# A recurrent kernel whose input products change from split float16 to float32, with its opening loads, late product groups and one VectorE operation placed anew

### What is the reference?

```python
# layer 0: an LSTM
xW = jnp.einsum('ntd,dg->ntg', x, Wx) + b
def step(carry, xw_t):
    prev_h, prev_c = carry
    a = xw_t + prev_h @ Wh
    i, f, o = (jax.nn.sigmoid(a[:, k * H:(k + 1) * H]) for k in range(3))
    g = jnp.tanh(a[:, 3 * H:])
    next_c = f * prev_c + i * g
    next_h = o * jnp.tanh(next_c)
    return (next_h, next_c), next_h

# layer 1: a GRU whose state passes through another layer after every 4th step
def step(h, inp):
    x_t, prop = inp
    comb = jnp.concatenate([x_t, h], axis=-1)
    z = jax.nn.sigmoid(comb @ Wz + bz)
    r = jax.nn.sigmoid(comb @ Wr + br)
    comb2 = jnp.concatenate([x_t, r * h], axis=-1)
    h_cand = jnp.tanh(comb2 @ Wh + bh)
    h_new = (1.0 - z) * h + z * h_cand
    h_next = jnp.where(prop, jnp.tanh(h_new @ Wp + bp), h_new)
    return h_next, h_new

x = x + lstm(x); out = x + gru(x)
```

### What does the change do?

- The wide products take the float32 weights and the float32 `x` as they are loaded: one float32 matmul for each tile in place of four float16 ones. The scaling of `x` and of the input weights ahead of them, and the split into halves, are gone; `x` is scaled block by block after its last group (`scale_block`).
- The first part of `x` is half as large and its load and that of the first weight piece come first on SyncE's queue; the other parts of `x`, the state weights and five of the seven GRU weight pieces are loaded from ScalarE's queue.
- 13 groups come before step 0, 37 beside steps 0 to 16, and 14 late, one in each of the steps 17 to 30; the one of step 17 stands ahead of the wait for the GRU's weights.
- The scaled update gate (`gru_zc`) is computed ahead of the candidate's sum instead of behind it.
- The kept sums of a step come back in four transfers of 32 partitions each.
- The last propagated state is no longer made; the closing comparison takes the gate values themselves.

The diff without the declarations and without the general form:

```diff
--- before.py
+++ after.py
@@ -20,12 +20,13 @@
 GRU_WARM = 24
 LSTM_ROUGH = 24
 GRU_ROUGH = 14
-X_CHUNKS = 4
 CHUNK = 4
 RING = 2 * CHUNK
 COLS = N * SEGS
 KEPT = 4 * COLS
 KEPT_RING = CHUNK
+
+BACK_PARTS = 4
 HALVES = (slice(0, N // 2), slice(N // 2, N))
 WHOLE = (slice(0, N),)
 
@@ -55,40 +55,34 @@
 WIDE_COLS = BLOCK * SEGS
 
 
-
-FIRST_CHUNK = 1
-FIRST_BLOCKS = (0, 1, 14, 15)
-SPLIT_ORDER = FIRST_BLOCKS + tuple(range(2, 14))
+X_PARTS = ((24, 8), (32, 16), (48, 16), (0, 16), (16, 8))
 
 GROUPS = [(s, k) for k in range(4) for s in (0, 1)] + [(s, k) for s in range(2, BLOCKS) for k in range(4)]
 
-FRONT = 52
+FRONT = 50
 WIDE_BANKS = (4, 5, 6)
-HEAD_GROUPS = 12
-LATE_STEPS = (17, 18, 19, 21, 22, 23, 25, 26, 27, 29, 30, 31)
+HEAD_GROUPS = 13
+LATE_STEPS = tuple(range(17, 31))
 STAGES = 4
 
 
 
-X_FIRST, STATES, GRU_WEIGHTS = 0, 5, 10
-SCALES = 11
-
-
-def x_weights(k): return 1 + k
-def h_weights(k): return 6 + k
-
-SPREAD_AFTER = {3: 0, 4: 2, 5: 6, 6: 7, 7: 8, 8: 9, 9: 10}
+STATES, GRU_WEIGHTS, SCALES = 0, 5, 6
+
+
+def h_weights(k): return 1 + k
+def x_weights(k): return SCALES + k
+
+SPREAD_AFTER = {0: 7, 1: 8, 2: 9, 3: 10, 4: 11}
+H_HIGH_AFTER = {9: 0, 10: 1, 11: 2, 12: 3}
+
+GRU_LOADS_AFTER = 6
...
-
-X_STEPS = {0: 3, 1: 0, 2: FIRST_CHUNK}
-LATE_SPLITS = {19: 14, 22: 15}
-X_ORDER = (2, 3, 0)
-
...
-        def parts_of(s):
-
-            front = 4 * s < FRONT
-            return (front_parts if front else late_parts)[:, s % 2]
+        def first_row(s):
+
+            return (L - LSTM_WARM + s * BLOCK) % L
+
+        def blocks_at(i):
+
+            def scaled_at(s):
+                return max([(s + 1) // 2] + [n for n in range(STEPS) if last_group(s) in groups_at(n)])
+
+            return [s for s in range(BLOCKS) if scaled_at(s) == i]
@@ -418,33 +408,27 @@
             eng.sem_clear(go[name])
 
 
+        def load_x(eng, c):
+            first, count = X_PARTS[c]
+            eng.dma_start(xs[:, first:first + count].rearrange("p l n s -> p (l n s)"),
+                          x[:, first * COLS:(first + count) * COLS]).then_inc(loaded_x[c], 16)
+
+        def load(eng, i):
+            eng.dma_start(arena[:, raw_slot(i), :], weights[:, i * PIECE:(i + 1) * PIECE]).then_inc(loaded[i], 16)
+
         @block.sync
         def _(sp):
+            load_x(sp, 0)
+            load(sp, 0)
             sp.dma_start(h0_raw[:], h0).then_inc(loaded_small, 16)
             sp.dma_start(bias_raw[:], biases).then_inc(loaded_small, 16)
-            chunk = L // X_CHUNKS
-
-            def load_x(c):
-                sp.dma_start(xs[:, c * chunk:(c + 1) * chunk].rearrange("p l n s -> p (l n s)"),
-                             x[:, c * chunk * COLS:(c + 1) * chunk * COLS]).then_inc(loaded_x[c], 16)
-
-            def load(i):
-                sp.dma_start(arena[:, raw_slot(i), :], weights[:, i * PIECE:(i + 1) * PIECE]).then_inc(loaded[i], 16)
-
-            load_x(FIRST_CHUNK)
-            for k in range(4):
-                load(k)
-            for c in X_ORDER:
-                load_x(c)
-            for k in range(4):
-                load(4 + k)
-            load(LSTM_PIECES + 6)
-
+            for k in range(1, 4):
+                load(sp, k)
...
 
             def store_group(q):
                 s, k = GROUPS[q]
-                first = SPLIT_ORDER[s] * BLOCK
+                first = s * BLOCK
                 sp.wait_ge(wide_taken, q + 1)
                 sp.dma_start(by_step[:, first:first + BLOCK, k, :],
                              staged[:, stage(q)].rearrange("p t n s -> p t (n s)")).then_inc(stored[stage(q)], 16)
@@ -452,22 +436,20 @@
             def bring_back(i):
                 n = i % L
                 for q, (s, k) in enumerate(GROUPS):
-                    if SPLIT_ORDER[s] == n // BLOCK and i < L:
+                    if s == n // BLOCK and i < L:
                         sp.wait_ge(stored[stage(q)], 16 * stage_uses(q))
-                if i >= KEPT_RING:
-                    sp.wait_ge(gate_sum, 4 * (i - KEPT_RING + 1))
-                sp.dma_start(kept_at(i).rearrange("p g n s -> p (g n s)"),
-                             kept_store[:, n * KEPT:(n + 1) * KEPT]).then_inc(x_back[i % KEPT_RING], 16)
+                for part_of_rows in range(BACK_PARTS):
+                    if i >= KEPT_RING:
+                        sp.wait_ge(gate_sum, 4 * (i - KEPT_RING + 1) + part_of_rows)
+                    rows = slice(part_of_rows * P // BACK_PARTS, (part_of_rows + 1) * P // BACK_PARTS)
+                    sp.dma_start(kept_at(i)[rows].rearrange("p g n s -> p (g n s)"),
+                                 kept_store[rows, n * KEPT:(n + 1) * KEPT]).then_inc(x_back[i % KEPT_RING], 16)
 
             for q in range(7):
                 store_group(q)
             for i in range(3):
                 bring_back(i)
-            store_group(7)
-            for j in range(4):
-                sp.wait_ge(wx_low, j + 1)
-                load(LSTM_PIECES + j)
-            for q in range(8, HEAD_GROUPS):
+            for q in range(7, HEAD_GROUPS):
                 store_group(q)
             for i in range(STEPS + 1):
                 if i + 3 < LSTM_STEPS:
@@ -560,9 +542,9 @@
             def lstm_wide(q):
 
                 s, k = GROUPS[q]
-                pe.wait_ge(wide_ready, s + 1)
+                pe.wait_ge(loaded_x[next(c for c, (row, count) in enumerate(X_PARTS) if row <= first_row(s) < row + count)], 16)
                 if q < 8:
-                    pe.wait_ge(wx_low, k + 1)
+                    pe.wait_ge(loaded[lstm_x(LSTM_ORDER[k])], 16)
                 if q < FRONT:
                     if q >= len(WIDE_BANKS):
                         pe.wait_ge(wide_taken, q - len(WIDE_BANKS) + 1)
@@ -572,12 +554,9 @@
                     pe.wait_ge(wide_taken, q)
                 for m in range(N):
                     for n in range(N):
-                        for w in range(2):
-                            for part_of_x in range(2):
-                                ins = mm(ps[:, wide_bank(q), m * WIDE_COLS:(m + 1) * WIDE_COLS],
-                                         part(lstm_x(LSTM_ORDER[k]), w)[:, n * D + m * P:n * D + (m + 1) * P],
-                                         parts_of(s)[:, n, part_of_x, :], start=m == n == w == part_of_x == 0,
-                                         stop=m == n == N - 1 and w == part_of_x == 1)
+                        ins = mm(ps[:, wide_bank(q), m * WIDE_COLS:(m + 1) * WIDE_COLS],
+                                 arena[:, lstm_x(LSTM_ORDER[k]), n * D + m * P:n * D + (m + 1) * P],
+                                 xs[:, first_row(s):first_row(s) + BLOCK, n, :], start=m == n == 0, stop=m == n == N - 1)
                 ins.then_inc(wide_mm, 1)
 
@@ -631,8 +610,6 @@
                 fast_product(gru_bank(P_), gru_h(P_), g_parts, True, True, gru_rough(g)).then_inc(p_mm, 1)
 
             pe.wait_ge(identity_made, 1)
-            for n in range(min(SPREAD_AFTER)):
-                max_spread(n)
             for q in range(HEAD_GROUPS):
                 lstm_wide(q)
                 for n, behind in SPREAD_AFTER.items():
@@ -653,6 +630,7 @@
                 for _ in lstm_at(i):
                     lstm_h_products(i, (2, 3))
                 if i == GRU_LATE:
+                    lstm_late(i)
                     pe.wait_ge(wg_low, GRU_PIECES)
                     pe.wait_ge(gru_bias, 1)
                 for g in gru_at(i):
@@ -662,7 +640,8 @@
                 for g in gru_at(i):
                     gru_x_products(g, (Z_, C_))
                     gru_rz(g)
-                lstm_late(i)
+                if i > GRU_LATE:
+                    lstm_late(i)
...
 
                 s, k = GROUPS[q]
                 g = LSTM_ORDER[k]
-                own = int(SPLIT_ORDER[s] not in FIRST_BLOCKS)
                 act.wait_ge(wide_mm, q + 1)
                 if stage_uses(q) > 1:
                     act.wait_ge(stored[stage(q)], 16 * (stage_uses(q) - 1))
@@ -778,37 +754,35 @@
                     ins = nc.scalar.activation(
                         staged[:, stage(q), :, m, :],
                         ps[:, wide_bank(q), m * WIDE_COLS:(m + 1) * WIDE_COLS].rearrange("p (t s) -> p t s", t=BLOCK),
-                        ACT.Identity, scale=x_sum_back[:, own, k:k + 1], bias=bias_raw[:, g * N + m:g * N + m + 1])
+                        ACT.Identity, bias=bias_raw[:, g * N + m:g * N + m + 1])
                 ins.then_inc(wide_taken, 1)
 
-            def scale_x(c, scale):
-                x_chunk = xs[:, c * chunk:(c + 1) * chunk]
-                nc.scalar.activation(x_chunk, x_chunk, ACT.Identity, scale=scale).then_inc(x_scaled, 1)
+            def scale_block(s):
+
+                act.wait_ge(state_scaled, 1)
+                act.wait_ge(wide_mm, last_group(s) + 1)
+                block_of_x = xs[:, first_row(s):first_row(s) + BLOCK]
+                nc.scalar.activation(block_of_x, block_of_x, ACT.Identity, scale=state_scale[:]).then_inc(x_scaled, 1)
 
...
 
```

(167 more changed lines are left out.)

26 lines of the change are left out of this document (6 added, 20 removed).

### Where does the old version spend its time?

The page is one execution under the profiler, slowest core; times in us unless marked ns, Lnnn a source line. Parts: engine busy times, 40 slices in busy tenths (PEclk is TensorE's granted clock), DMA queues, the critical chain, the costliest instruction groups (busy, mean ns, idle before and its releaser), DMA issues.

```text
span 1122.2 us, 70185 instructions; the slowest of 8 cores (1113.1 to 1122.2 us)
## 1 busy us (share of the span) xinstructions
PE 1057.1 (94%) x32028; PEld 1047.2 (93%) x32028; DVE 809.8 (72%) x2288; ACT 538.1 (48%) x1491; POOL 244.7 (22%) x505
## 2 busy tenths in 40 slices
PE   2999999998999999999999999999999999999994
PEld 1999999998999999999999999999999999999994
DVE  6868344437566688888888877777877788887784
ACT  2576466645455544444444444444444444444441
POOL 1011011011111111122222222222222222222221
PEclk9999999999999999999999999999999999999997
DMA  8987233322211211111111111101111111111000
GB/s 273 281 247 187 80 87 96 85 79 69 59 33 51 60 32 33 33 32 43 41 30 36 42 32 43 39 26 42 42 42 32 32 41 34 42 42 41 24 14 15
DMA packets 54403, 72.78 MB, mean 65 GB/s; under 512 B 3536, under 2 KB 36304, under 8 KB 51664
## 3 DMA queue, kind: packets, MB, share of 16 engines
q1 hardware_dynamic: 54096, 68.19, 20.8%
HBM read 47.20 MB, written 20.97 MB: 61 GB/s over the span
## 4 chain that ended last, share of the span: by engine, by line
PE 87%; DVE 7%; issue 3%; ACT 2%; DMA 1%; POOL 0%; DVEq 0%; SPq 0%; POOLq 0%
PE ps L555 66%; PE ps L577 21%; DVE zc L1341 1%; DVE fresh L1348 1%; ACT shared L778 1%; DVE pre L1243 1%; DMA xs<-in_x 1%; DVE g_both L1243 1%; DVE g_parts L1360 1%; DVE shared L1357 0%; ACT g_both L789 0%; DVE piece_max L1100 0%; DVE g_parts L1358 0%; ACT gates L789 0%; DVE shared L1355 0%
## 5 line engine op out<-in xcount | busy, mean ns | idle before, releaser
L555 PE MATMUL ps<-h_parts,arena 128*128 128x64 f16 (+1 forms) x11712 | 368.8, 191 | 5.8 <-DVE h_parts L1313 2.3
L555 PEld LDWEIGHTS ps<-h_parts,arena 128*128 128x128 f16 x11712 | 350.6, 98 | 7.5 <-issue 3.9
L555 PE MATMUL ps<-x_parts,arena 128*128 128x64 f16 (+1 forms) x7776 | 242.9, 192 | 2.0 <-issue 1.6
L555 PEld LDWEIGHTS ps<-x_parts,arena 128*128 128x128 f16 x7776 | 232.2, 98 | 2.7 <-issue 2.4
L1243 DVE TENSOR_REDUCE pre<-ps 128x128 f32<-128x384 f32 x320 | 174.4, 553 | 39.5 <-PE ps L555 38.8
L577 PE MATMUL ps<-g_both,arena 128*128 128x128 f16 x3328 | 192.3, 221 | 5.8 <-DVE arena L1144 2.1
L577 PEld LDWEIGHTS ps<-g_both,arena 128*128 128x128 f16 x3328 | 189.2, 99 | 6.3 <-issue 6.2
L1243 DVE TENSOR_REDUCE g_both<-ps 128x128 f32<-128x384 f32 (+1 forms) x286 | 152.6, 533 | 53.5 <-PE ps L555 52.2
L789 ACT ACTIVATE gates<-pre,back_half 128x128 f32<-128x128 f32 x240 | 95.4, 397 | 168.9 <-DVE pre L1243 168.8
L789 ACT ACTIVATE g_both<-g_both,back_half 128x128 f32<-128x128 f32 x176 | 70.7, 402 | 190.7 <-DVE g_both L1243 189.8
L555 PE MATMUL ps<-g_parts,arena 128*128 128x64 f16 (+1 forms) x4560 | 148.5, 192 | 14.2 <-DVE g_parts L1360 8.1
(11 more groups left out here) (124 smaller groups left out, 1012.9 us busy)
## 6 DMA issues: line engine op xcount, KB each, us to landing
shared<-kept_store SPq DMA_DIRECT2D x104, 256.0 KB, 3.1
kept_store<-shared SPq DMA_DIRECT2D x64, 256.0 KB, 2.6
arena<-in_weights SPq DMA_DIRECT2D x15, 1024.0 KB, 16.4
xs<-in_x SPq DMA_DIRECT2D x4, 1024.0 KB, 21.7
out<-shared SPq DMA_DIRECT2D x16, 256.0 KB, 2.3
h_raw<-in_h SPq DMA_DIRECT2D x1, 2.0 KB, 1.7
bias_raw<-in_biases SPq DMA_DIRECT2D x1, 16.0 KB, 2.8
```

Source lines behind the costliest of these rows:

```text
L555: ins = mm(slots(b)[:, 1:1 + parts, m, :], part(piece, w)[:, n * D + m * P:n * D + (m + 1) * P], state[:, n, 0:parts, :], start=first and ...
```

### How fast was the old version?

| what | value |
|---|---|
| median of three runs | 1117.1 us (1116.29 to 1118.94) |
| the profiled execution | 1124.01 us, span of its slowest core 1122.2 us |
| spans of the cores | 1113.1 to 1122.2 us, granted clock 0.986 to 0.990 |
| TensorE matmul busy | 1057.1 us (94%) |
| VectorE, ScalarE, GpSimd busy | 809.8 (72%), 538.1 (48%), 244.7 us (22%) |
| chain of waits, by engine | TensorE 87%, VectorE 7%, issue 3%, ScalarE 2%, DMA 1% |

### What was predicted before the run?

TensorE was taken to bound the kernel, busy 1057 of 1122 us. Gains of 14.5 and 2 us in the opening, 3 us for gate and late groups and 0.5 us at the close made 20 us: 1097 us, range 1080 to 1132.

### Did it help?

Run time went down by 1.1%.

The changed kernel takes 1105.1 us (median of four, 1104.41 to 1105.64) against 1116.9 us of the kernel before (median of four, 1116.29 to 1118.94). The ratio is 0.9891, 95% interval 0.9873 to 0.9908: faster by 11.8 us, where 20 us were predicted. The profiled execution took 1105.64 us; its slowest core, core 0, has a span of 1103.9 us. In some executions the cores of one die show a lower granted clock and the time is some per cent longer; every median and ratio here leaves these out.

What follows compares the result with a forecast made beforehand.

Steps and rivals of the forecast that it cites:

- opening: Start of the kernel: first wide group at 8.5 us instead of 22.98, 14.5 us gained; small gaps about 2 us more.
- the update gate: GRU steps: out of the new state's way, part of TensorE's 8.1 us wait goes; 3 us together with the late groups.
- the late groups: Later steps that now run thin: wide groups fill them, 3 us gained together with the update gate's move.
- the close: End of the kernel: a few VectorE operations fewer, 0.5 us gained.
- the transfers: Kept sums of a step: splitting their return in four costs nothing, as they come back steps ahead.
- float32 products: Wide groups: one float32 product costs four float16 ones, 225 ns; 16 take 3.6 us, 64 groups stay at 230 us.
- break-even: Wide groups: the gain is used up at 3.9 us a group; each 0.1 us on a group is 6.4 us.
- the strongest objection: Wide groups: float32 weight loading not hidden, 4.6 us a group, 64 us added, about 1161 us; slower given 0.23.

### Why the sign was right and the parts were not

The prediction said 1097 us by a sum of 20 us: 16.5 us from an opening whose first group starts earlier, 3 us from the update gate moved ahead of the candidate's sum and from the late groups, 0.5 us at the close, nothing from the transfers, and float32 products that cost what float16 ones do. The change measured 1116.9 to 1105.1 us, 11.8 us.

**The main cause is the update gate's place.** Moved alone in the kernel before, it gave a ratio of 0.9936 (0.9911 to 0.9960), 7.2 us; the whole change gives 0.9891 (0.9873 to 0.9908), and 0.9921 (0.9896 to 0.9946) on another chip. With the gate alone put back in the changed kernel, two runs took 1121.6 and 1122.7 us beside 1123.9 us of the kernel before. The chain of a step without the move reads: candidate's and forget sums, then the gate for 0.35 us, the fresh part, the new state, then TensorE, which has waited about 0.3 us. That wait comes in every fourth step, ahead of the product of the propagation layer, where TensorE has only 32 products of the input to do meanwhile instead of 96. Between 420 and 1040 us it is 15 waits and 4.6 us a core in the kernel before, as many in the changed kernel with the gate put back, and none in any of the seven traces with the gate ahead. The prediction named the mechanism and mis-sized it. It took a part of the 8.1 us that TensorE was seen to wait for the new state's low half and shared 3 us with the late groups; there were other waits of the same chain, 5.3 us for the new state's float32 form (`DVE shared L1355`, eight times, between 90 and 450 us), of which 2.3 us were left with the gate ahead alone. With it the idle time between 250 and 420 us fell from 11.2 to 7.6 us and the granted clock there rose from 0.965 to 0.975.

**The opening was the step that failed.** The prediction gave it 16.5 us, 14.5 of them because the first group would start at 8.5 instead of 23 us. It did start at 10.1 us. But a group needs one of four stages, a stage is free when its store has landed, and the loads of the opening run beside the stores: the store on the chain takes 25.1 us to land, where the median store of the kernel takes 2.6 us. The kernel before had slow stores as well, up to 20.2 us: its first one, issued at 29.6 us, landed at 49.8 us, the changed kernel's on the chain, issued at 21.3 us, at 46.5 us. So these stores came in at about the same time, and what the groups had won at the start they waited for here. TensorE's idle time in the first 100 us is 23.0 us against 23.5 us before, and the state's first product comes some 6.5 us later than before for equal work. With four weight pieces issued six groups later that idle time fell to 16.5 us, the state's first product began at 75.7 instead of 87.1 us, and the ratio was 0.9824 (0.9784 to 0.9864). The prediction had looked at what the first group waits for and not at what lets the ninth and later ones go on. The Trainium skill, "DMA: Bandwidth & Descriptors", section "Queues, rings and completion order", says that each DMA engine takes turns between the queues it has work for, a packet at a time. The landing times of the stores, 25.1 us beside loads and 2.6 us in the median, agree with stores that share the engines with loads.

**TensorE's clock made the opening slower still.** In the changed kernel's first 100 us the mean granted clock is 0.91 to 0.95 on the eight cores, where before it was 1.00. On the slowest core the two longer gaps are followed by the lower level, 1.2 of 2.4 GHz (the mean is 0.57 from 47.8 to 54 us and 0.71 from 80.2 to 86 us), a gap of 2.15 us is not (1.00): the group behind a gap of 5.95 us took 6.36 us, those behind it 3.79 us (by the timeline's rows), 2.6 us more, and the group behind a gap of 4.96 us took 5.44 us, 1.6 us more. The first two groups took 10.03 instead of 7.24 us, 2.8 us more, where the kernel before lost 1.4 us on its first one (5.02 against 3.60 us), though the granted clock reads 1.00 there in both. Together that is 5.6 us of the 6.5 us by which the state's first product is late. Between 250 and 420 us the granted clock is higher than before, 0.981 against 0.965, and over the whole span TensorE's busy time, averaged over the cores, is the same: 1054.5 against 1054.6 us.

**Float32 products cost what was assumed.** A group takes 3.62 us instead of 3.60 us, against a break-even that the prediction had put at 3.9 us; the strongest objection, that the weights' loading would show, did not come about. The load itself is longer, 198 ns in the float32 rows against 99 ns in the float16 rows of the wide products, but a float32 matmul instruction lasts 283 ns against 221 ns and hides it, with half as many of them. The Trainium skill, "TensorE: Matmul & The Clock Gate", section "Weight-path perf modes — Fast Weight Load (FWL) and DoubleRow", says that the fast load is not used for float32; the 198 ns against 99 ns agree with that.

**The four transfers were dismissed too easily.** It was said that they cost and give nothing. TensorE has short waits, mostly below 0.5 us, for which the profile names no engine. They are waits for its next instructions: all 635 of them between 420 and 1040 us, in nine traces, ended 1.2 to 1.7 us after a 16 KB packet of the instruction queue had come in, and such packets come only every 3.8 us. With one transfer of 256 KB a step these waits are 5.0 us a core in the changed kernel, and 4.4 us in the kernel before with the gate ahead; with four of 64 KB, on three chips, 0.4 to 2.4 us. On one and the same chip it was 5.0 against 1.9 us. Before a wait the packet came late, and nearly twice as many bytes of other transfers as usual had started before it (159 against 84 KB in 2.5 us, with one transfer). How the large transfer holds the packet up was not shown. In total time the transfers' share stays open: with one transfer the changed kernel had a ratio of 0.9943 (0.9920 to 0.9966), but the kernel before with the gate ahead and four transfers measured 0.9939 (0.9913 to 0.9964), no better than with the gate alone, and issued at once or spread the four transfers gave 0.9926 and 0.9921. The Trainium skill, "Runtime: NRT & Kernel Launch", section "Instruction fetch mechanics", says that an engine's instructions come in blocks of 16 KiB through a DMA queue of its own; the 16 KB packets agree with that.

**The late groups and the close** gave what was left. Between 250 and 420 us the idle time is 11.2 us before, 7.6 us with the gate ahead alone, 7.5 us with all of the change but the gate, and 5.5 us in the changed kernel. So what the rest of the change does there, the new spread of the late groups above all, is worth 2 to 4 us of idle time. No run took them alone. The close went from 14.8 us between the last fresh part and the end of the span to 13.8 us.

### What carries over to other kernels?

In a loop whose main engine is 98% busy, follow the chain through one step and ask which operation on it could have run earlier, while its engine waited for something else: 0.35 us moved out of the chain was worth 7 us, more than 13 us of earlier start. Look at more than one step: here the wait came only in every fourth, where the least other work stood ahead of the product that needs the state. When an opening is made to start sooner, follow a few rounds of its buffers, not the first round alone: loads issued earlier can delay the stores that free the buffers, and what counts is when the first dependent step begins. Put bulk loads that are needed late behind the stores that are needed now.

### What did the runs show of the hardware that was not expected?

A store of 256 KB that lands in 2.6 us in the median took 25.1 us beside the opening's loads, at 282 to 285 GB/s. TensorE's fetch of its next instructions showed as waits without a name, up to 1.0 us each; with one 256 KB transfer a step they cost 5.0 us of 620, with four of 64 KB 1.9 us. One kernel differs between chips by more than many changes are worth: the changed one took 1105.1 us on one and 1116.8 us on another, where TensorE's idle time in the steps without wide groups was 4.8 us instead of 1.3 us.
